# Two neighbouring stages of a macaron network: who issues the loads, and how often q is stored

## Chip, core, metric

The kernel runs on one core of a Trainium2 chip. The metric is the device time of one execution in microseconds; less is better. The core has a matrix engine (TensorE, PE in the rows), VectorE (DVE), ScalarE (ACT), GpSimd (POOL), and SyncE (SP), which here issues transfers. 16 DMA engines move the data. A transfer is issued by an engine's own instruction stream, in order.

## What is computed

Two layers over x of 2 x 2048 tokens by 256 features. The part that the change touches is the middle of the second layer: the result of a mixture of experts is added to x, and sparse attention follows.

```python
x = x + 0.5 * ffn(layernorm(x))                       # folded butterfly FFN
x = x + mamba(layernorm(x))                           # state space scan
x = x + 0.5 * ffn(layernorm(x))
x = x + 0.5 * moe(layernorm(x))                       # 8 experts, top 2
qkv = layernorm(x) @ w_qkv.T                          # 16 heads of 16
attn = softmax(where(mask, q @ k.T * 0.25, -inf))     # causal & (|i-j| <= 128 | j % 64 == 0)
x = x + (attn @ v) @ w_out.T
x = x + 0.5 * moe(layernorm(x))
```

## The kernel before

The program is a row of stages, each a block with its own instruction stream per engine and a barrier between one stage and the next. Two of them matter here.

**The qkv stage** (`qkv_block`) goes over 8 blocks of 512 tokens. For each block it loads `x` (512 KB) and the experts' two results per token, `got` (two transfers of 512 KB), into one of three buffers (`load`, L1835 to L1841). VectorE adds the results to x (`combine`, L1914) and normalises it; TensorE transposes it and multiplies it with the weights of q, k and v. Each factor of a product is split into a high and a low part of a reduced float type, and the products high x high, low x high and high x low are summed. ScalarE copies q to `qT`, takes the strided keys `kS`, and writes the high part of q and k (`high`, two buffers, L1949). VectorE writes the low part (`low`, L102). SP stores the new x (`store_x`, L1865) and then the parts of q and k to `q_parts` and `k_parts` in HBM (`store`, L1860), each transfer being 8 heads x 16 features x 512 tokens, 256 KB: for each of the two halves of the features, q goes out as high, low and high again, k as high and low. That is ten stores per block.

SP's order is written out by hand: x and got of block 0, the weights, block 1, zero pads for k; then for each block i the load of block i+2, the store of x of block i+1, and the ten stores of block i. A load waits until x of the block that had the buffer is stored (`x_stored`) and normalised. A store waits for `low`. ScalarE and VectorE, before they write `high` or `low` of block i, wait until the stores of block i-2 have landed (`stored`). In VectorE's order stand `combine` and the normalisation of block i+1, then the low parts and v of block i, then the low part of the transposed x of block i+1. ScalarE's order is: transposed x of block i, then the copies of q and k of block i. The stage ends when all stores have landed (L1879).

**The attention stage** (`attend_block`) goes over 32 tiles of 128 queries. For each tile SP loads (`load_qk`, L2085 and L2088) the keys `Kw` and the queries `qz`, laid out so that one matmul sums high x high, low x low, low x high and high x low: on the 64 partitions of one of two heads the keys are high, low, high, low, and the queries high, low, low, high. It is because of the last two that q was stored as high, low, high: rows 16 to 48 of a head give low, high in one transfer. The loads of tile t+1 are issued when the scores of tile t-1 are done, and TensorE waits for them (`qk_in`) at the first scores of tile t+1. After tile 0's loads SP issues 16 small transfers (`vrows`) ahead of tile 1's.

Of the kernel before, what the change touches and what calls it, by code (L numbers as in the profile page):

```python
# [11 lines left out]
F32 = mybir.dt.float32  # L12
# [7 lines left out]
P = 128  # L20
BATCH, SEQ, D = 2, 2048, 256
TOK = BATCH * SEQ
KD = D // P
BLK = 512
NBLK = TOK // BLK
# [14 lines left out]
HEADS, HD = 16, 16  # L40
# [42 lines left out]
def tiles(dram, i, n=TPB):  # L83

    return dram[bass.ds(i * (n * P), n * P), :].rearrange("(j p) d -> p j d", p=P)
# [1716 lines left out]
def qkv_block(nc, g, a, qkv, x_in, done_dram, x_out, q_parts, k_parts):  # L1802
# [5 lines left out]
    with ExitStack() as ctx:  # L1808
        r = Room(nc, ctx, "qkv")
        _, xn, stat, mv, xT_ps, xT, s = ln_room(r)  # L1810
        NB = 3
# [20 lines left out]

        @block.sync
        def _(sp):
            def load(i):  # L1835
                if i >= NB:
                    sp.wait_ge(x_stored[i % NB], 16 * (i // NB))
                    sp.wait_ge(s["ln"], LN_OPS * (i - NB + 1))
                sp.dma_start(x[i % NB][:], tiles(x_in, i)).then_inc(x_loaded[i % NB], 16)
                for j in range(TOPK):  # L1840
                    sp.dma_start(got[i % NB][:, j], tiles(done_dram, j * NBLK + i)).then_inc(fetched[i % NB], 16)  # L1841

            load(0)
            for name, t in w.items():
                sp.dma_start(t[:], a[name].rearrange("(k p) n -> p k n", p=P)).then_inc(w_in, 16)
            load(1)
            for b in range(BATCH):
                for c in range(2 * D // P):
                    sp.dma_start(k_parts[c * P:(c + 1) * P, b * SPAD:b * SPAD + P],
                                 g["zeros"][:, 0:P]).then_inc(pad_stored, 16)  # L1850

            def store(i, b):

                for n, dram, pad, order in ((0, q_parts, 0, (high[i % 2], low[i % 2], high[i % 2])),
                                            (1, k_parts, (b + 1) * P, (high[i % 2], low[i % 2]))):
                    sp.wait_ge(qk_low, 2 * KD * i + (n + 1) * KD)
                    rows = dram.rearrange("(f h s d) t -> f s h d t", f=KD, s=len(order), d=HD)
                    for f in range(KD):
                        for j, part in enumerate(order):
                            sp.dma_start(rows[f, j][:, :, bass.ds(i * BLK + pad, BLK)], part[:, n * KD + f, :].bitcast(F32))\  # L1860
                                .then_inc(stored[n][i % 2], 16)

            def store_x(i):
                sp.wait_ge(combined, 16 * (i + 1))
                sp.dma_start(tiles(x_out, i), x[i % NB][:]).then_inc(x_stored[i % NB], 16)  # L1865

            store_x(0)
            for i in range(NBLK):
                if i + 2 < NBLK:
                    load(i + 2)  # L1870
                if i < LAST:
                    store_x(i + 1)
                store(i, i // BPB)
            for b in range(NB):
                sp.wait_ge(x_stored[b], 16 * len(range(b, NBLK, NB)))
            sp.wait_ge(pad_stored, 16 * BATCH * 2 * D // P)
            for n in range(2):
                for p in range(2):
                    sp.wait_ge(stored[n][p], 16 * NBLK // 2 * KD * (3 - n))  # L1879

        @block.gpsimd
        def _(pool):
# [8 lines left out]
        @block.vector  # L1891
        def _(dve):
            def lows(i):
                for m in range(2 * KD):
                    dve.wait_ge(qk_taken, 2 * KD * i + m + 1)
                    if i >= 2:
                        dve.wait_ge(stored[m // KD][i % 2], 16 * KD * (3 - m // KD) * (i // 2))
                    low_part(nc.vector, low[i % 2][:, m, :], qk_ps[m][:], high[i % 2][:, m, :]).then_inc(qk_low, 1)

            def take_v(i, b):  # L1900
                for m in range(NV):
                    dve.wait_ge(v_full, NV * i + m + 1)
                    nc.vector.tensor_copy(value_rows(qkv["v"])[:, bass.ds(i * TPB + (b + 1 + 2 * m), 2), :, 0:HD],
                                          v_ps[m][:].rearrange("p t (h d) -> p t h d", h=HEADS)).then_inc(v_taken, 1)

            def combine(i):
                dve.wait_ge(x_loaded[i % NB], 16 * (i // NB + 1))
                dve.wait_ge(fetched[i % NB], 16 * TOPK * (i // NB + 1))
                for j in range(TOPK):
                    if j:  # L1910
                        dve.wait_ge(combined, 16 * i + 8)
                    for c in range(TPB):
                        n = j * NT + i * TPB + c
                        nc.vector.scalar_tensor_tensor(  # L1914
                            out=x[i % NB][:, c, :], in0=got[i % NB][:, j, c, :], scalar=g["share"][:, n:n + 1],
                            in1=x[i % NB][:, c, :], op0=ALU.mult, op1=ALU.add).then_inc(combined, 2)

            combine(0)
            ln_vector(nc, dve, 0, x[0], xn, stat, mv, norm_sems)
            dve.wait_ge(w_high, 3)  # L1920
            for name, t in w.items():
                low_part(nc.vector, ws[name][1][:], t[:], ws[name][0][:]).then_inc(w_low, 1)
            ln_low(nc, dve, 0, xT, xT_ps, s)
            for i in range(LAST):
                combine(i + 1)
                ln_vector(nc, dve, i + 1, x[(i + 1) % NB], xn, stat, mv, norm_sems)
                lows(i)
                take_v(i, i // BPB)
                ln_low(nc, dve, i + 1, xT, xT_ps, s)
            lows(LAST)  # L1930
            take_v(LAST, 1)

        @block.scalar
        def _(act):
            def take_xT(i):
                ln_high(nc, act, i, xT, xT_ps, s, v_full, NV * i)

            def take_qk(i, b):

                for m in range(2 * KD):  # L1940
                    act.wait_ge(qk_full, 2 * KD * i + m + 1)
                    if m < KD:
                        nc.scalar.copy(qkv["qT"][:, m, bass.ds(i * BLK, BLK)], qk_ps[m][:])
                    else:
                        nc.scalar.copy(qkv["kS"][:, m - KD, bass.ds(i * (BLK // SPARSE), BLK // SPARSE)],
                                       qk_ps[m][:, 0:BLK:SPARSE])
                    if i >= 2:
                        act.wait_ge(stored[m // KD][i % 2], 16 * KD * (3 - m // KD) * (i // 2))
                    nc.scalar.copy(high[i % 2][:, m, :], qk_ps[m][:]).then_inc(qk_taken, 1)  # L1949

            act.wait_ge(w_in, 16 * 3)
            for name, t in w.items():
                nc.scalar.copy(ws[name][0][:], t[:]).then_inc(w_high, 1)
            take_xT(0)
            for i in range(LAST):
                take_qk(i, i // BPB)
                take_xT(i + 1)
            take_qk(LAST, 1)
# [33 lines left out]
def attend_block(nc, g, a, qkv, q_parts, k_parts, x_in, x_out):  # L1992
# [9 lines left out]
    with ExitStack() as ctx:  # L2002
# [40 lines left out]
        block = ctx.enter_context(nc.Block())  # L2043
        LAST = NT - 1
        N_IN = 7
        QK_IN = 16 * 8

        def wait(eng, name, value):

# [22 lines left out]
        def _(sp):  # L2072
# [6 lines left out]
            def load_qk(t, p, b):  # L2079
                wait(sp, "S_ready", NGR * (t - 1))  # L2080
                for o in range(2):
                    for half in range(2):
                        rows = slice(o * 64 + half * 32, o * 64 + half * 32 + 32)
                        k = k_parts.rearrange("(j o r) t -> o r j t", o=2, r=2 * HD)[o]
                        sp.dma_start(Kw[p][rows, :, :].bitcast(F32), k[:, :, bass.ds(t * P + b * P, W2)]).then_inc(qk_in[p], 16)  # L2085

                        q3 = q_parts.rearrange("(j o r) t -> o r j t", o=2, r=3 * HD)[o]
                        sp.dma_start(qz[p][rows, :, o, :].bitcast(F32), q3[half * HD:half * HD + 2 * HD, :, bass.ds(t * P, P)])\  # L2088
                            .then_inc(qk_in[p], 16)

            sp.wait_ge(s["zeroed"], 2)
            load_qk(0, 0, 0)
# [361 lines left out]
def attention(nc, g, a, x_in, done_dram, x_mid, x_out):  # L2454

    with ExitStack() as ctx:
        r = Room(nc, ctx, "qkv_out")
        qkv = dict(qT=r.sb("qT", [P, KD, TOK]), kS=r.sb("kS", [P, KD, BATCH * NSTR]),
                   v=r.sb("v", [P, BATCH * (QT + 1) * VROW + STRIP - VW]))
        q_parts = nc.dram_tensor("q_parts", (3 * D, TOK), F32).ap()  # L2460
        k_parts = nc.dram_tensor("k_parts", (2 * D, BATCH * SPAD), F32).ap()
        qkv_block(nc, g, a, qkv, x_in, done_dram, x_mid, q_parts, k_parts)
        attend_block(nc, g, a, qkv, q_parts, k_parts, x_mid, x_out)
# [112 lines left out]
```

## Time and profile before

| | us |
|---|---|
| median of 3 runs | 3322.34 (3321.98 to 3333.99) |
| profiled execution, its own time | 3325.79 |
| span of that execution | 3324.0 |
| qkv stage in it | about 2045 to 2212 |
| attention stage | about 2212 to 2783 |

The rows further down come from this one execution. Times in them are microseconds from the start of the span. A row of a timeline is: start, duration, engine, line, operation, output <- inputs, count; in square brackets the idle time of the engine ahead of it and what ended that. SPq and ACTq are the transfer-issuing streams of SyncE and ScalarE; the duration of such a row is that of the issue, not of the transfer.

### The profile page before, as it was taken

The numbers are of one execution on the slowest core, as the hardware profiler recorded it, in microseconds if no ns is written. First come the engines' busy times: TensorE is split into PE (matmuls) and PEld (weight loads), VectorE is DVE, ScalarE is ACT, GpSimd is POOL, SyncE is SP. The second block draws the span as 40 slices with busy tenths as digits, with TensorE's granted clock in tenths as the row PEclk, the third lists the DMA queues.
The fourth block names the chain that finished last, engine by engine and source line by source line (L and its number), as shares of the span: only waits on it lengthen the run. The fifth ranks groups of instructions, "written<-read, shape, count | busy, mean of one in ns | idle before, by whom it ended". The sixth has DMA issues, their size and how long they took to land. (4 is left out here: it accounts for less than half of the span.)

```text
span 3324.0 us, 54445 instructions
## 1 busy us (share of the span) xinstructions
PE 2661.3 (80%) x20624; PEld 2182.6 (66%) x20624; DVE 1957.9 (59%) x3154; ACT 1728.6 (52%) x3182; POOL 1382.8 (42%) x744
## 2 busy tenths in 40 slices
PE   0499867888899888798499996648888887499993
PEld 0398644566666556697479996536666666389992
DVE  8754416888888889554633333646666665533333
ACT  0443427898888988442154442225555553154540
POOL 8110007988888987111076771000000001267750
PEclk9699888999999999898599998879999996599996
DMA  6111634332233330213333323765555555323216
GB/s 245 51 44 33 190 112 78 85 78 63 56 78 90 78 68 25 70 45 114 134 105 103 99 69 98 250 195 112 107 108 108 111 111 182 100 84 104 95 52 210
DMA packets 280768, 344.02 MB, mean 103 GB/s; under 512 B 29939, under 2 KB 222325, under 8 KB 277844
## 3 DMA queue, kind: packets, MB, share of 16 engines
q1 hardware_dynamic: 264020, 304.97, 33.9%
q0 software_dynamic: 12288, 31.60, 2.9%
q10 hardware_dynamic: 4224, 4.19, 0.4%
q8 instruction: 162, 2.65, 0.3%
q14 instruction: 74, 0.61, 0.1%
HBM read 234.37 MB, written 108.02 MB: 103 GB/s over the span
## 5 line engine op out<-in xcount | busy, mean ns | idle before, releaser
L912 POOL TENSOR_TENSOR mam_dBu<-mam_Bq,mam_dtu 128x1024 f32<-128x1024 f32 x256 | 603.1, 2386 | 37.4 <-DVE mam_h L1073 21.4
L1073 DVE TENSOR_TENSOR_SCAN mam_h<-mam_dA_ps,mam_h_last,mam_dBu 128x512 f32<-128x512 f32 x384 | 466.1, 1267 | 63.8 <-ACT mam_dA_ps L972 40.8
L1170 PE MATMUL mam_hT_ps<-g_ident,mam_h 128*128 128x128 f32 x2048 | 331.9, 298 | 73.0 <-ACT mam_hT L985 70.3
L1170 PEld LDWEIGHTS mam_hT_ps<-g_ident,mam_h 128*128 128x128 f32 x2048 | 273.3, 196 | 162.9 <-ACT mam_hT L985 117.7
L972 ACT ACTIVATE mam_dA_ps<-mam_dt,g_neg_A 128x512 f32<-128x512 f32 x512 | 364.5, 712 | 18.9 <-DVE mam_h L1073 17.6
L1692 ACT ACTIVATE expert_hid_high<-expert_h_ps,expert_b 128x512 fp32r<-128x512 f32 x256 | 176.4, 689 | 352.7 <-PE expert_h_ps L98 326.4
L985 ACT COPY mam_hT<-mam_hT_ps 128x512 f32<-128x512 f32 x512 | 307.4, 601 | 63.7 <-PE mam_hT_ps L1170 63.5
L102 DVE TENSOR_TENSOR expert_hid_low<-expert_h_ps,expert_hid_high 128x512 fp32r<-128x512 f32 x256 | 177.1, 692 | 233.1 <-ACT expert_h_ps L1692 233.1
L1318 POOL TENSOR_TENSOR route_rstd<-route_mv,g_minus_half 128x4 f32<-128x4 f32 x16 | 19.4, 1214 | 676.7 <-DVE route_mv L1334 676.7
L2248 ACT ACTIVATE att_probs<-att_S_ps,att_shift 128x256 f32<-128x256 f32 x512 | 201.0, 476 | 189.3 <-DVE att_shift L2156 185.6
L96 PE MATMUL expert_y_ps<-expert_w_high,expert_hid_high 128*128 128x256 f32 x1024 | 285.6, 279 | 0.0
L97 PE MATMUL expert_y_ps<-expert_w_high,expert_hid_low 128*128 128x256 f32 x1024 | 283.1, 277 | 0.0
L98 PE MATMUL expert_y_ps<-expert_w_low,expert_hid_high 128*128 128x256 f32 x1024 | 282.9, 276 | 0.0
L1611 POOL DMA_INDIRECT done<-expert_y,g_send x128 | 127.5, 996 | 219.1 <-DVE expert_y L1725 204.8
L96 PE MATMUL expert_h_ps<-expert_xT_high,expert_w_high 128*128 128x512 f32 x512 | 202.2, 395 | 7.6 <-DVE expert_xT_low L102 7.6
L98 PE MATMUL expert_h_ps<-expert_xT_low,expert_w_high 128*128 128x512 f32 x512 | 203.7, 398 | 0.0
L97 PE MATMUL expert_h_ps<-expert_xT_high,expert_w_low 128*128 128x512 f32 x512 | 203.1, 397 | 0.0
L2152 DVE TENSOR_REDUCE att_top_w<-att_S_ps 128x4 f32<-128x1024 f32 x128 | 156.8, 1225 | 75.2 <-PE att_S_ps L2323 74.6
L1601 POOL DMA_INDIRECT expert_x<-rows,g_fetch x128 | 131.9, 1030 | 163.4 <-issue 96.4
L1725 DVE TENSOR_TENSOR expert_y<-expert_y_ps,expert_b 128x256 f32<-128x256 f32 x128 | 54.5, 425 | 239.9 <-PE expert_y_ps L98 239.9
L97 PEld LDWEIGHTS expert_y_ps<-expert_w_high,expert_hid_low 128*128 128x128 f32 x1024 | 192.5, 188 | 0.1
L98 PEld LDWEIGHTS expert_y_ps<-expert_w_low,expert_hid_high 128*128 128x128 f32 x1024 | 192.4, 188 | 0.0
(310 smaller groups left out, 6823.4 us busy)
## 6 DMA issues: line engine op xcount, KB each, us to landing
mam_Bq<-bc_T SPq DMA_DIRECT2D x32, 1024.0 KB, 13.3
att_Kw<-k_parts SPq DMA_DIRECT2D x128, 256.0 KB, 4.8
proj_T<-inp_o SPq DMA_DIRECT2D x16, 1024.0 KB, 5.9
done<-g_zeros SPq DMA_DIRECT2D x32, 512.0 KB, 8.2
expert_w<-in_fc_T_dram SPq DMA_DIRECT2D x16, 1024.0 KB, 5.0
expert_w<-in_fc_dram SPq DMA_DIRECT2D x16, 1024.0 KB, 5.9
att_qz<-q_parts SPq DMA_DIRECT2D x128, 128.0 KB, 5.1
mam_hs<-proj_T SPq DMA_DIRECT2D x8, 1030.0 KB, 6.1
```

Source lines behind the costliest of these rows:

```text
L96: nc.tensor.matmul(out, lhs[0], rhs[0], start=start, stop=False)
L97: nc.tensor.matmul(out, lhs[1], rhs[0], start=False, stop=False)
L98: return nc.tensor.matmul(out, lhs[0], rhs[1], start=False, stop=stop)
L102: return engine.tensor_tensor(low, x, high.bitcast(F32), ALU.subtract)
L912: nc.gpsimd.tensor_tensor(dBu[b // 2 % NB][:], Bq[q][:, m:m + 2, :], dtu[:, k:k + 1, :].to_broadcast([P, 2, BLK]), ALU.mult)\
L972: nc.scalar.activation(dA_ps[b % NA][:], dt[c % 2][:, k, :], ACT.Exp, scale=g["neg_A"][:, k, st:st + 1]).then_inc(s["dA_ready"], 1)
L985: nc.scalar.copy(hT[e % NT_][:], hT_ps[e % NP][:]).then_inc(s["hT_taken"], 1)
L1073: nc.vector.tensor_tensor_scan(h[U % NH][:, m, :], dA_ps[b % NA][:], dBu[b // 2 % NB][:, m % 2, :], first, ALU.mult, ALU.add).then_inc(s[" ...
L1170: t = nc.tensor.transpose(hT_ps[e % NP][:, j * P:(j + 1) * P], flat[:, tile * QS + j::NTB], g["ident"][:])
L1692: nc.scalar.activation(h, h_ps[n % NHP][:], ACT.Relu, bias=b1[e % 2][:, m:m + 1], scale=1.0)\
L2152: nc.vector.tensor_reduce(top_w[:, h], S_ps[gr % 2][:], AX.X, ALU.max).then_inc(s["tops"], 1)
L2248: nc.scalar.activation(probs[gr][:, h, :], S_ps[gr % 2][:, h, :], ACT.Exp, bias=shift[:, hh:hh + 1], scale=0.25).then_inc(s["exp_done"], 1)
```

## The change

It has three parts. In the qkv stage the loads of x and got move from SP to ScalarE; the high part of q is stored once; and in the attention stage q's swapped rows are read by two transfers of 16 rows where one of 32 rows read them.

```diff
@@ qkv_block, sync
-            def load(i):
-                if i >= NB:
-                    sp.wait_ge(x_stored[i % NB], 16 * (i // NB))
-                    sp.wait_ge(s["ln"], LN_OPS * (i - NB + 1))
-                sp.dma_start(x[i % NB][:], tiles(x_in, i)).then_inc(x_loaded[i % NB], 16)
-                for j in range(TOPK):
-                    sp.dma_start(got[i % NB][:, j], tiles(done_dram, j * NBLK + i)).then_inc(fetched[i % NB], 16)
-
-            load(0)
             for name, t in w.items():
                 sp.dma_start(t[:], a[name].rearrange("(k p) n -> p k n", p=P)).then_inc(w_in, 16)
-            load(1)
...
-                for n, dram, pad, order in ((0, q_parts, 0, (high[i % 2], low[i % 2], high[i % 2])),
-                                            (1, k_parts, (b + 1) * P, (high[i % 2], low[i % 2]))):
+                for n, dram, pad in ((0, q_parts, 0), (1, k_parts, (b + 1) * P)):
...
-                        for j, part in enumerate(order):
+                        for j, part in enumerate((high[i % 2], low[i % 2])):
...
-                if i + 2 < NBLK:
-                    load(i + 2)
@@ qkv_block, scalar: the same load(i), with act for sp
+            load(0)
+            load(1)
             act.wait_ge(w_in, 16 * 3)
...
             take_xT(0)
             for i in range(LAST):
+                if i + 2 < NBLK:
+                    load(i + 2)
                 take_qk(i, i // BPB)
                 take_xT(i + 1)
@@ attend_block, load_qk
-                        q3 = q_parts.rearrange("(j o r) t -> o r j t", o=2, r=3 * HD)[o]
-                        sp.dma_start(qz[p][rows, :, o, :].bitcast(F32), q3[half * HD:half * HD + 2 * HD, :, bass.ds(t * P, P)])\
-                            .then_inc(qk_in[p], 16)
+                    q2 = q_parts.rearrange("(j o r) t -> o r j t", o=2, r=2 * HD)[o]
+                    for to, fr, n in ((0, 0, 2 * HD), (2 * HD, HD, HD), (3 * HD, 0, HD)):
+                        sp.dma_start(qz[p][o * 64 + to:o * 64 + to + n, :, o, :].bitcast(F32),
+                                     q2[fr:fr + n, :, bass.ds(t * P, P)]).then_inc(qk_in[p], 16)
```

The counts that the waits compare with follow (`stored` of q two per half instead of three, `QK_IN` ten instead of eight), and `q_parts` has 2 x 256 rows instead of 3 x 256.

What SP issues in one steady block of the qkv stage, before: a load (x, then got twice), the store of x, and ten stores (`high` and `low` are the parts of q and k).

```order
L1839 DMA qkv_x<-x 128x4x256
L1841 DMA qkv_got<-done 128x4x256 x2
L1865 DMA x<-qkv_x 128x4x256
L1860 DMA q_parts<-qkv_high 8x16x512
L1860 DMA q_parts<-qkv_low 8x16x512
L1860 DMA q_parts<-qkv_high 8x16x512 x2
L1860 DMA q_parts<-qkv_low 8x16x512
L1860 DMA q_parts<-qkv_high 8x16x512
L1860 DMA k_parts<-qkv_high 8x16x512
L1860 DMA k_parts<-qkv_low 8x16x512
L1860 DMA k_parts<-qkv_high 8x16x512
L1860 DMA k_parts<-qkv_low 8x16x512
```

And now, in the same place:

```order
L1854 DMA x<-qkv_x 128x4x256
L1849 DMA q_parts<-qkv_high 8x16x512
L1849 DMA q_parts<-qkv_low 8x16x512
L1849 DMA q_parts<-qkv_high 8x16x512
L1849 DMA q_parts<-qkv_low 8x16x512
L1849 DMA k_parts<-qkv_high 8x16x512
L1849 DMA k_parts<-qkv_low 8x16x512
L1849 DMA k_parts<-qkv_high 8x16x512
L1849 DMA k_parts<-qkv_low 8x16x512
```

14 transfers on SP became nine: three loads are gone from it and two stores of the high part of q.

What ScalarE does between two transposed blocks now; ahead of the change its stream had the same rows without the two of L1942 and L1944.

```order
L151 CAST qkv_xT_high<-qkv_xT_ps 128x512 x2
L1942 DMA qkv_x<-x 128x4x256
L1944 DMA qkv_got<-done 128x4x256 x2
L1930 COPY qkv_out_qT<-qkv_qk_ps 128x512
L1936 CAST qkv_high<-qkv_qk_ps 128x512
L1930 COPY qkv_out_qT<-qkv_qk_ps 128x512
L1936 CAST qkv_high<-qkv_qk_ps 128x512
L1932 COPY qkv_out_kS<-qkv_qk_ps 128x8
L1936 CAST qkv_high<-qkv_qk_ps 128x512
L1932 COPY qkv_out_kS<-qkv_qk_ps 128x8
L1936 CAST qkv_high<-qkv_qk_ps 128x512
```

The three issues, with their two waits from block 3 on, stand between the transposed x and the first copy of q.

What SP issues for one tile of the attention stage, before:

```order
L2085 DMA att_Kw<-k_parts 32x8x256
L2088 DMA att_qz<-q_parts 32x8x128
L2085 DMA att_Kw<-k_parts 32x8x256
L2088 DMA att_qz<-q_parts 32x8x128
L2085 DMA att_Kw<-k_parts 32x8x256
L2088 DMA att_qz<-q_parts 32x8x128
L2085 DMA att_Kw<-k_parts 32x8x256
L2088 DMA att_qz<-q_parts 32x8x128
```

And now:

```order
L2084 DMA att_Kw<-k_parts 32x8x256 x2
L2088 DMA att_qz<-q_parts 32x8x128
L2088 DMA att_qz<-q_parts 16x8x128 x2
L2084 DMA att_Kw<-k_parts 32x8x256 x2
L2088 DMA att_qz<-q_parts 32x8x128
L2088 DMA att_qz<-q_parts 16x8x128 x2
```

Eight transfers became ten with the same bytes, and the keys of one half of the heads now go ahead of their queries.

## Rows read from the trace of the kernel before

**Rows 1.** Windows: stretch, its length, busy us per engine, TensorE clock, DMA share, GB/s.
```profile
2076.00:2211.00 135.00, 82.20 (x395) 68.58 (x393) 76.21 (x191) 32.04 (x70) 6.04 (x6) 0.78 0.66 237
...
2197.00:2210.00 13.00, 0.00 (x0) 0.00 (x0) 0.00 (x0) 0.00 (x0) 0.00 (x0) 0.58 0.52 203
3280.00:3290.00 10.00, 0.00 (x0) 0.00 (x0) 7.02 (x18) 0.00 (x0) 0.00 (x0) 0.50 1.09 361
...
2232.00:2247.00 15.00, 10.77 (x109) 8.22 (x107) 10.55 (x23) 8.79 (x23) 0.00 (x0) 1.00 1.15 200
```

**Rows 2.** VectorE's timeline, qkv stage: the first operation of five blocks.
```profile
2052.82 3.45 DVE L1914 SCALAR_TENSOR_TENSOR qkv_x<-qkv_got,g_share,qkv_x 128x256 f32<-128x256 f32 x8 [13.35 <-DMA qkv_got<-done]
...
2066.05 3.44 DVE L1914 SCALAR_TENSOR_TENSOR qkv_x<-qkv_got,g_share,qkv_x 128x256 f32<-128x256 f32 x8
...
2078.83 3.45 DVE L1914 SCALAR_TENSOR_TENSOR qkv_x<-qkv_got,g_share,qkv_x 128x256 f32<-128x256 f32 x8
...
2134.04 3.45 DVE L1914 SCALAR_TENSOR_TENSOR qkv_x<-qkv_got,g_share,qkv_x 128x256 f32<-128x256 f32 x8 [5.49 <-DMA qkv_got<-done]
...
2152.32 3.45 DVE L1914 SCALAR_TENSOR_TENSOR qkv_x<-qkv_got,g_share,qkv_x 128x256 f32<-128x256 f32 x8 [5.41 <-DMA qkv_got<-done]
```

**Rows 3.** Groups by line, VectorE, 2078 to 2195: busy, mean ns, idle before.
```profile
L1914 DVE SCALAR_TENSOR_TENSOR qkv_x<-qkv_got,g_share,qkv_x 128x256 f32<-128x256 f32 x48 | 20.1, 481 | 28.1 <-DMA qkv_got<-done 27.5
```

**Rows 4.** SP's timeline: first store, load of block 3, last store, next stage.
```profile
2075.36 0.77 SPq L1860 DMA_DIRECT2D q_parts<-qkv_high  x1
...
2087.03 1.08 SPq L1839 DMA_DIRECT2D qkv_x<-x  x1
...
2200.81 0.61 SPq L1860 DMA_DIRECT2D k_parts<-qkv_low  x1
2212.51 0.36 SPq L2077 DMA_DIRECT2D att_hmask<-in_hmask_dram  x1
```

**Rows 5.** The view of transfers, 2076 to 2211: all packets, then two kinds.
```profile
DMA packets 21959, 31.98 MB, mean 237 GB/s; under 512 B 974, under 2 KB 11726, under 8 KB 21958
...
q_parts<-qkv_high SPq DMA_DIRECT2D x32, 256.0 KB
...
q_parts<-qkv_low SPq DMA_DIRECT2D x16, 256.0 KB
```

**Rows 6.** ScalarE's timeline: the first copy of q in an early and a later block.
```profile
2093.55 0.59 ACT L1943 COPY qkv_out_qT<-qkv_qk_ps 128x512 f32<-128x512 f32 x1 [2.73 <-PE qkv_qk_ps L98]
...
2150.00 0.59 ACT L1943 COPY qkv_out_qT<-qkv_qk_ps 128x512 f32<-128x512 f32 x1 [5.99 <-PE qkv_qk_ps L98]
```

**Rows 7.** SP's timeline, start of the qkv stage.
```profile
2045.21 0.37 SPq L1839 DMA_DIRECT2D qkv_x<-x  x1
2045.62 1.06 SPq L1841 DMA_DIRECT2D qkv_got<-done  x2
...
2048.00 0.46 SPq L1845 DMA_DIRECT2D qkv_wv_T<-in_wv_T_dram  x1
...
2052.17 4.92 SPq L1849 DMA_DIRECT2D k_parts<-g_zeros  x8
```

**Rows 8.** SP's timeline in attention: tiles 0, 1 and a later one.
```profile
2219.43 0.45 SPq L2088 DMA_DIRECT2D att_qz<-q_parts  x1
...
2230.67 0.43 SPq L2085 DMA_DIRECT2D att_Kw<-k_parts  x1
2231.14 0.45 SPq L2088 DMA_DIRECT2D att_qz<-q_parts  x1
...
2409.38 0.32 SPq L2088 DMA_DIRECT2D att_qz<-q_parts  x1
```

**Rows 9.** TensorE's timeline: the first scores of tiles 0, 1 and a later one.
```profile
2226.38 0.61 PE L2319 MATMUL att_S_ps<-att_wmask,att_identb 128*128 128x512 bf16 x1 [3.83 <-DMA att_qz<-q_parts]
...
2241.03 0.39 PE L2319 MATMUL att_S_ps<-att_wmask,att_identb 128*128 128x512 bf16 x1 [2.23 <-DMA att_qz<-q_parts]
...
2425.79 0.38 PE L2319 MATMUL att_S_ps<-att_wmask,att_identb 128*128 128x512 bf16 x1
```

**Rows 10.** The page's DMA issues: count, KB each, median us to landing.
```profile
att_qz<-q_parts SPq DMA_DIRECT2D x128, 128.0 KB, 5.1
```

More of the change, by code:

```diff
@@ L1852, in store @@
             def store(i, b):
-                for n, dram, pad, order in ((0, q_parts, 0, (high[i % 2], low[i % 2], high[i % 2])),
-                                            (1, k_parts, (b + 1) * P, (high[i % 2], low[i % 2]))):
+                for n, dram, pad in ((0, q_parts, 0), (1, k_parts, (b + 1) * P)):
                     sp.wait_ge(qk_low, 2 * KD * i + (n + 1) * KD)
-                    rows = dram.rearrange("(f h s d) t -> f s h d t", f=KD, s=len(order), d=HD)
+                    rows = dram.rearrange("(f h s d) t -> f s h d t", f=KD, s=2, d=HD)
                     for f in range(KD):
-                        for j, part in enumerate(order):
+                        for j, part in enumerate((high[i % 2], low[i % 2])):
                             sp.dma_start(rows[f, j][:, :, bass.ds(i * BLK + pad, BLK)], part[:, n * KD + f, :].bitcast(F32))\
@@ L1878, in _ @@
                 for p in range(2):
-                    sp.wait_ge(stored[n][p], 16 * NBLK // 2 * KD * (3 - n))
+                    sp.wait_ge(stored[n][p], 16 * NBLK // 2 * KD * 2)
         @block.gpsimd
@@ L1896, in lows @@
                     if i >= 2:
-                        dve.wait_ge(stored[m // KD][i % 2], 16 * KD * (3 - m // KD) * (i // 2))
+                        dve.wait_ge(stored[m // KD][i % 2], 16 * KD * 2 * (i // 2))
                     low_part(nc.vector, low[i % 2][:, m, :], qk_ps[m][:], high[i % 2][:, m, :]).then_inc(qk_low, 1)
@@ L1947, in take_qk, with load @@
                     if i >= 2:
-                        act.wait_ge(stored[m // KD][i % 2], 16 * KD * (3 - m // KD) * (i // 2))
+                        act.wait_ge(stored[m // KD][i % 2], 16 * KD * 2 * (i // 2))
                     nc.scalar.copy(high[i % 2][:, m, :], qk_ps[m][:]).then_inc(qk_taken, 1)
+            def load(i):
+                if i >= NB:
+                    act.wait_ge(x_stored[i % NB], 16 * (i // NB))
+                    act.wait_ge(s["ln"], LN_OPS * (i - NB + 1))
+                act.dma_start(x[i % NB][:], tiles(x_in, i)).then_inc(x_loaded[i % NB], 16)
+                for j in range(TOPK):
+                    act.dma_start(got[i % NB][:, j], tiles(done_dram, j * NBLK + i)).then_inc(fetched[i % NB], 16)
+            load(0)
+            load(1)
             act.wait_ge(w_in, 16 * 3)
@@ L2045, in attend_block @@
         N_IN = 7
-        QK_IN = 16 * 8
+        QK_IN = 16 * 10
         def wait(eng, name, value):
@@ L2459, in attention @@
                    v=r.sb("v", [P, BATCH * (QT + 1) * VROW + STRIP - VW]))
-        q_parts = nc.dram_tensor("q_parts", (3 * D, TOK), F32).ap()
+        q_parts = nc.dram_tensor("q_parts", (2 * D, TOK), F32).ap()
         k_parts = nc.dram_tensor("k_parts", (2 * D, BATCH * SPAD), F32).ap()
```

## The prediction

> **What bounds the kernel now.** The change touches two neighbouring stages, so I read only those. I read the windows view first, then VectorE's timeline, then the queue of SyncE (SP), then the transfers counted by kind.
>
> In the windows view [rows 1] the qkv stage (2046 to 2211 us) has TensorE busy for 82 of 135 us and VectorE for 76 of 135. Neither is the bound. The DMA column is the one to see. While only stores of q and k are under way (2197 to 2210, every other engine idle) it reads a share of 0.52 at 203 GB/s, and it stays there to the end. In the combine stage, whose transfers are 128 rows wide, it reads 1.09 at 361 GB/s. So a q or k store keeps half of the 16 DMA engines fully busy and leaves the other half idle. One store is 256 KB, or 262,144 B; at 203 GB/s that is 1.29 us.
>
> The Trainium skill ("DMA: Bandwidth & Descriptors", section on why a DMA increments its semaphore by 16) says how many engines a transfer gets: the largest number up to 16 that divides the slowest dimension of both sides, and the lowest-numbered ones. A store of shape 8x16x512 would get eight, always the same eight; the share of 0.52 agrees.
>
> VectorE's timeline [rows 2] shows the result. While its rows are there in time, one block of 512 tokens takes 12.78 us (2066.05 to 2078.83). From the third block on, the combine step waits some 5.4 us in every block for `qkv_got`, and a block takes 18.28 us (2134.04 to 2152.32). Five such waits and a tiny one make 27.5 us [rows 3]. SP issues without a pause; x and got of block 3 go out only at 2087.03, behind all stores of block 0 [rows 4].
>
> Is it SP's order or the eight engines? Count the work after the first store [rows 5]: 32 + 16 + 16 + 16 = 80 stores of q and k (the row with x16 stands for three), 80 x 1.29 = 103.3 us on the eight engines. The rest is 31.98 - 20.97 = 11.01 MB, spread over all 16, at 361 GB/s 30.5 us. The sum is 133.8 us. The stretch itself, from the first store's issue at 2075.36 to the opening of the next stage at 2212.51 [rows 4], is 137.2 us. The 3.4 us between them are the first data's start and the last landing. The eight engines are hardly ever free, and the stage ends when they have drained: SP issues its last store at 2200.81, and 11.7 us pass until the opening. A block alone gives 10 x 1.29 + 2.10 MB / 361 GB/s = 18.7 us against the 18.28 read.
>
> **The change part by part.**
> *One q store less per half of features.* Two stores per block go, 16 in all: 16 x 1.29 = 20.7 us less work on the eight engines. This is on the path: -20.7.
>
> *Loads on ScalarE's queue.* They no longer stand behind the stores in SP's order, but they pass through the same engines with the same bytes. The drained total does not change by it. Does anything new run dry? A block now needs 8 x 1.29 + 5.8 = 16.1 us of the eight engines, and VectorE's own pace is 12.78 us, so computing runs ahead and the stores always queue. A load issued at the start of a block's work is needed one block later. It is 1.57 MB in rows of 1 KB, 96 per engine, 4.4 us at 361 GB/s. If they take turns with rows of stores (2 KB each, 16 per store and engine), 96/16 x 1.29 = 7.7 us of stores come in between; 12.1 us in all, less than the block. VectorE's waits on `qkv_got` therefore mostly go, and waits on stored q and k (`high`, `low` free again) take their place. The small gaps of the drain may close: 0 to -1; I take -0.5.
>
> The Trainium skill ("DMA: Bandwidth & Descriptors", rules for kernel authors) speaks against this half of the change: spreading transfers over issuing engines does not help bandwidth and only saves issue time. By it this part is worth nothing; a reading that credits it with all of VectorE's waits would give 27.5 us. The trace agrees with the rule as far as 133.8 of 137.2 us goes.
>
> *What ScalarE pays.* Each load is three issues in its own stream, ahead of the copies of q and k. With an empty queue they take 0.37 + 1.06 = 1.4 us [rows 7]. ScalarE sits idle in that place for 2.7 us at the fastest and 6.0 in the usual block [rows 6]. It also waits there for `x_stored` of block i-1; that store stands right behind the stores of block i-3, whose landing VectorE and ScalarE have already waited for, so about 2 us at most. The sum, 3.4, is inside 6.0; it is beyond 2.7, but that is an early block, where no such wait exists yet. Cost 0; what is queued behind it are the copies that feed `low` and the stores, and its cover is the backlog of stores.
>
> *The start.* Before, block 0 had the queue first, then the weights, block 1, the zero pads. Now ScalarE issues block 0 while SP issues weights and pads. If the queues take turns, block 0 lands later by up to the 0.79 MB of weights (2.2 us at 361 GB/s) and part of the pads (0.39 MB of 0.52, 1.1 us): 0 to 3.3 us. VectorE starts on that landing (2052.82 [rows 2]) and runs on without slack to the first store, so it moves the whole drain. I take +2.5, nearer to full turns, since the issues coincide (2045.21 to 2048.0 [rows 7]).
>
> *Attention, start.* Ten transfers per tile instead of eight, same bytes. An issue takes 0.45 to 0.49 us [rows 8]. At tile 0 the queue is full, so the matmul's start at 2226.38, after a wait of 3.83 us, follows the data and not the issue; at tile 1 (2241.03, wait 2.23 [rows 9]) the issue start moves by two issues, 0.98 us. Bounds 0 (hidden by a queue at a share of 1.15 [rows 1]) and 4 x 0.49 = 2.0; I take +1.0.
>
> *Attention, rest.* In a later tile the last load is issued at 2409.38 [rows 8], lands 5.1 us later [rows 10] and is needed at 2425.79 [rows 9]: 11 us of cover against 1 us of issues. Cost 0 in 30 tiles; without the cover it would be 0.98 x 30 = 29 us.
>
> **Sum**: -20.7 - 0.5 + 2.5 + 1.0 = -17.7 us. The profiled execution took 3325.8 us (span 3324.0), so it would become 3308.1. The median of the runs shown is 3322.3, 3.5 lower than the profiled one, which gives 3304.6; I say 3305.
>
> **The rivals.**
> *A. The loads were the limit.* With two queues the engines mix better than a sum says, and VectorE runs near its 12.78 us. Then all of the 27.5 us of waits go, about 3296. For it: VectorE waits for nothing but loads. Against: the drain, 113.1 us of work from the first store on (2075.4 + 2.5), cannot end before 2191. Chance 10%.
>
> *B. Less than the sum.* Loads and stores that take turns leave VectorE waiting for rows again (say 2 us in five blocks), the start costs its 3.3 and attention its 2.0. From -20.7 that leaves -5 to -13 (with one half to two us per block), or 3309 to 3317. For it: loads are needed only some 4 us after they would land. Against: a backlog of a whole block hides such waits from the drain. Chance 20%.
>
> *C. Slower: ScalarE stands behind `x_stored`.* The x store is in SP's order behind the eight stores of a block. If ScalarE waits there for a whole block's drain, 16.1 us where 6.0 are idle, its copies come 10.1 us late in each of the five loads that have this wait, and the backlog of stores that should cover them runs out: 50.5 + 3.3 + 2.0 - 20.7 = +35, about 3357. It decides from a wait of some 10 us on (20.7 over five, plus the cover of 6.0). Against: the stores ahead of that x store are those of block i-3, two blocks older. Chance 4%.
>
> *D. It does not do what it says.* The drain is set by something that 16 stores less don't shorten, for example the pace of VectorE behind late loads. Then 0 to -3, about 3321. Chance 5%.
>
> **How the numbers follow.** The forecast has 61%, with its own range of 3300 (both small costs at 0) to 3308. A change of this kernel can be told from none from about 0.5% on, 16.6 us, which is 3305.7; the forecast stands just beyond, and some 42 of its 61 points lie there. Faster: 42 + 10 = 52%. Same: 19 + 20 (B) + 5 (D) = 44%. Slower: C, 4%. The range takes in the forecast, half of A and most of B: 3297 to 3317.
>
> **What would show it.** In the changed kernel's windows: a share of about 0.52 in the tail of the stage and hardly less than that anywhere from the first store on. 64 stores of q and k, and 116 us from the first store's issue to the opening of attention (137.2 now), which comes at about 2194. The steady block on VectorE 15.7 to 16.1 us, its idle time ahead of `qkv_low` and no longer ahead of `qkv_x`. The first combine at 2054 to 2056. ScalarE's copies no later than VectorE's work asks. In attention, waits for `att_qz` at tiles 0 and 1 alone. A tail at a share below 0.5, gaps between stores, a block under 14 us or loads waited for in every block would each prove a step wrong.

## The result and the profile after

| | before | changed |
|---|---|---|
| median of 20 runs, us | 3324.29 (3321.00 to 3333.99) | 3317.64 (3309.97 to 3328.95) |
| profiled execution, us | 3325.79 | 3319.96 |
| stage's first load to first combine | 7.6 | 10.0 |
| first store's issue to opening of attention ("the drain") | 137.2 | 126.3 |
| attention, to the next stage's first load | 570.8 | 573.6 |

The ratio is 0.9978, 95% interval 0.997 to 0.9987: a gain of 7 us where 19 were forecast (3305; range 3297 to 3317), small but clear of no change. The three terms of the traced executions make 2.4 - 10.9 + 2.8 = -5.7 us, the whole of their -5.8. So the question is why a drain that should have lost 21 us lost 11.

VectorE's timeline of the changed kernel, the first operation of each block, against [rows 2]:

```profile
2054.93 3.46 DVE L1901 SCALAR_TENSOR_TENSOR qkv_x<-qkv_got,g_share,qkv_x 128x256 f32<-128x256 f32 x8 [15.76 <-DMA qkv_got<-done]
2068.16 3.44 DVE L1901 SCALAR_TENSOR_TENSOR qkv_x<-qkv_got,g_share,qkv_x 128x256 f32<-128x256 f32 x8
2081.93 3.44 DVE L1901 SCALAR_TENSOR_TENSOR qkv_x<-qkv_got,g_share,qkv_x 128x256 f32<-128x256 f32 x8
2099.09 3.45 DVE L1901 SCALAR_TENSOR_TENSOR qkv_x<-qkv_got,g_share,qkv_x 128x256 f32<-128x256 f32 x8 [4.30 <-DMA qkv_got<-done]
2111.87 3.45 DVE L1901 SCALAR_TENSOR_TENSOR qkv_x<-qkv_got,g_share,qkv_x 128x256 f32<-128x256 f32 x8
...
2138.59 3.44 DVE L1901 SCALAR_TENSOR_TENSOR qkv_x<-qkv_got,g_share,qkv_x 128x256 f32<-128x256 f32 x8
2155.30 3.44 DVE L1901 SCALAR_TENSOR_TENSOR qkv_x<-qkv_got,g_share,qkv_x 128x256 f32<-128x256 f32 x8
```

The waits for `qkv_got` are gone but for one of 4.3 us. Before, they were 27.5 us [rows 3]. VectorE starts its eighth and last block at 2155.30; before, the block that started at 2152.32 was the seventh. The stage profits much less. What it waits for now stands in the view of waits, 2078 to 2204 (total, times, longest):

```profile
ACT qkv_high L1936 <- DMA k_parts<-qkv_low: 15.5, 4, 6.1
DVE qkv_low L102 <- ACT qkv_high L1936: 15.0, 5, 5.0
...
DVE qkv_x L1901 <- DMA qkv_got<-done: 4.3, 1, 4.3
```

ScalarE waits for landed stores of k, and VectorE for ScalarE. The stores' landing is the limit, as forecast. SP's timeline shows the first store, the last one and the next stage, against [rows 4]:

```profile
2077.47 0.77 SPq L1849 DMA_DIRECT2D q_parts<-qkv_high  x1
...
2193.35 1.21 SPq L1849 DMA_DIRECT2D k_parts<-qkv_low  x1
2203.72 0.36 SPq L2076 DMA_DIRECT2D att_hmask<-in_hmask_dram  x1
```

The windows (columns as in [rows 1]) tell how the engines drained:

```profile
2078.00:2203.00 125.00, 76.30 (x406) 64.75 (x405) 76.16 (x192) 31.34 (x70) 6.04 (x6) 0.81 0.66 222
2164.00:2168.00 4.00, 2.87 (x26) 2.63 (x24) 3.87 (x7) 1.50 (x3) 0.00 (x0) 1.00 0.49 148
2174.00:2176.00 2.00, 2.00 (x18) 1.96 (x17) 0.74 (x2) 0.37 (x2) 0.00 (x0) 1.00 0.52 150
2186.00:2196.00 10.00, 0.00 (x0) 0.00 (x0) 0.00 (x0) 0.00 (x0) 0.00 (x0) 0.50 0.53 204
2198.00:2200.00 2.00, 0.00 (x0) 0.00 (x0) 0.00 (x0) 0.00 (x0) 0.00 (x0) 0.50 0.24 90
2200.00:2202.00 2.00, 0.00 (x0) 0.00 (x0) 0.00 (x0) 0.00 (x0) 0.00 (x0) 0.50 0.07 26
```

Two things are new. There are thin stretches, where the share is nearly that of eight busy engines (0.49 to 0.52) and 148 to 150 GB/s move instead of 204. And the end is ragged: a share of 0.24, then 0.07, about one engine of 16, in the last four microseconds. The kernel before holds its 0.52 nearly to the end and then falls off within two microseconds. The same windows for it:

```profile
2208.00:2210.00 2.00, 0.00 (x0) 0.00 (x0) 0.00 (x0) 0.00 (x0) 0.00 (x0) 0.50 0.52 200
2210.00:2212.00 2.00, 0.00 (x0) 0.00 (x0) 0.00 (x0) 0.00 (x0) 0.00 (x0) 0.50 0.18 70
```

What is under way in a thin stretch? The view of transfers says it for 2164 to 2168, and for 2186 to 2196:

```profile
q1 hardware_dynamic: 314, 0.59, 48.6%
```

```profile
q1 hardware_dynamic: 1055, 2.04, 52.6%
```

Only SP's queue (q1) is moving in both; ScalarE's loads run on q10 and are absent. The single packets of the trace show what is slow. In the second stretch all 996 packets of 2 KB take 84 ns. In the first 264 of 285 take about as long (90 ns at most), but 17 take more than 150 ns, the longest 872. So in a thin stretch packets are not slower in general: a few hang.

TensorE's first waits in attention, tiles 0 and 1, against 3.83 and 2.23 of [rows 9]:

```profile
2218.31 0.99 PE L2323 MATMUL att_S_ps<-att_Kw,att_qz 128*128 128x256 f32 x2 [4.73 <-DMA att_qz<-q_parts]
2233.98 0.58 PE L2323 MATMUL att_S_ps<-att_Kw,att_qz 128*128 128x256 f32 x2 [3.30 <-DMA att_qz<-q_parts]
```

### The profile page after: what moved, and what is told of

It reads as the page before. It is cut to its first block and busy times, and to the rows that moved or that the text cites. A ratio compares the mean times of both kernels' runs of the same rounds, so it can differ in the third digit from the quotient of the medians.

```text
span 3318.2 us, 54482 instructions
## 1 busy us (share of the span) xinstructions
PE 2656.3 (80%) x20561; PEld 2180.9 (66%) x20624; DVE 1957.7 (59%) x3154; ACT 1726.0 (52%) x3182; POOL 1382.8 (42%) x744
```

## The experiments

The kernel before was timed beside each group of runs: 3325.5, 3327.3, 3326.5 and 3325.8 us. Each entry gives the median, the ratio to before with its interval, and from its trace the drain as in the table above.

**Which part does what?** First, the changed kernel with `load` back in SP's order as it was:

```diff
+            load(0)
             for name, t in w.items():
                 sp.dma_start(t[:], ...).then_inc(w_in, 16)
+            load(1)
...
             for i in range(NBLK):
+                if i + 2 < NBLK:
+                    load(i + 2)
```

> The changed kernel with the loads of x and got back on SP, in the old order; q's high part stored once and attention's two transfers for the swapped rows stay. Theory 1 (second queue): the drain of the qkv stage gave back about 10 us of its 20.7 because loads on a queue of their own put the DMA engines out of step. Then this kernel has the whole 20.7: the stretch from the first store's issue to the opening of attention is 116 to 118 us (137.2 before, 126.3 in the changed kernel), the start is that of before, and the time is 16 to 19 us under before. Theory 2 (two buffers): the 10 us are lost because with 16 stores less ScalarE and SP wait for each other over high and low. Then this kernel loses them as well: 124 to 127 us, and 8 to 11 us under before.

3311.2 us, 0.9954 (0.994 to 0.9967), drain 117.2. SP's timeline, then two windows of its end:

```profile
2077.99 0.77 SPq L1859 DMA_DIRECT2D q_parts<-qkv_high  x1
2195.22 0.36 SPq L2076 DMA_DIRECT2D att_hmask<-in_hmask_dram  x1
```

```profile
2078.00:2194.00 116.00, 81.04 (x400) 67.73 (x398) 76.81 (x192) 31.82 (x70) 6.04 (x6) 0.83 0.69 240
2192.00:2194.00 2.00, 0.00 (x0) 0.00 (x0) 0.00 (x0) 0.00 (x0) 0.00 (x0) 0.50 0.48 186
```

The 16 stores are worth about what was forecast: the drain is 19.9 us shorter (20.7 said). VectorE waits 3.0 to 3.3 us for `qkv_got` in every block here, five times, and this kernel is the faster one.

Second, the kernel before with `load` moved to ScalarE and nothing else.

> The kernel before with only its loads of x and got moved to ScalarE; ten stores per block as before. Theory 1: slower than before by 8 to 14 us (10 in the drain, 2 at the start), with engines out of step at the end of the drain: a tail of some us at a DMA share of about 0.07. Theory 2: slower by the start's 2 us alone, the stretch of the stores 136 to 138 us.

3333.2 us, 1.003 (1.0018 to 1.0043). The part that looks like the cure for 27.5 us of waits makes the kernel slower by itself. In its trace the first combine comes 2.5 us later after the first load, and the drain is 137.6 against 137.2: with ten stores per block the move costs the drain nothing. This execution is 7.4 us longer than the traced one of the kernel before, and the two terms make 2.9 of it. Of the rest 2.2 lie ahead of the stage's first load, 1.0 in attention, whose reads are as before, and 1.3 behind attention, all outside what the move touches. Why the median of 12 executions is 7.7 us higher is therefore not shown beyond these 2.9.

Third, the kernel before with three transfers for q per half where one of them takes the third copy of the rows.

> The kernel before, q still stored three times, but attention reads q's swapped rows in two transfers of 16 rows and the keys of a half of the heads ahead of its queries. The qkv stage is unchanged. As predicted: attention 1 us longer (0 to 2), 570.8 us before. What the changed kernel's trace reads: 2.8 us longer, at tiles 0 and 1. If the cost is real and not of the trace, 2.5 to 3 us here; if it hangs on how the drain ends, under 1.5.

3328.3 us, 1.0005 (0.9996 to 1.0014); attention 572.0 us against 570.8. A cost of about 1 us is possible and not shown: the interval takes in no change, and attention took 571.8 us where the loads alone were moved and its reads were as before.

**Is the changed kernel's drain an accident?** The changed kernel again, and later the one with stores once again.

> The changed kernel once more beside the others, on their chip, for its spread and a second trace. Theory 1: its times spread by over 10 us, as engines fall out of step by chance, and the stretch of the stores is between 120 and 130 us; theory 2: the same stretch as in the first trace, 126.3, within 1 us.

3319.8 us, 0.9976 (0.9965 to 0.9988), drain 129.1.

> The kernel with q's high part stored once and the loads still on SP, a second time: its first trace had a drain of 117.2 us and its median was 3311.2. Theory that the loads' move costs the time in the drain whatever the execution: drain 116 to 120 again, median 3308 to 3313. Theory that the drain only varies from execution to execution: anything from 117 to 129 us, and a median nearer to the changed kernel's 3318.

3310.3 us, 0.9953 (0.9934 to 0.9971), drain 117.0. The drain with the loads on SP repeats to 0.3 us; with them on ScalarE it is 9 to 12 us longer, twice.

The packets of 2 KB (8192 in each of these drains) tell the two kernels apart in the same way. With the loads on SP 97 and 96 of them took over 150 ns; in the changed kernel it was 201 and 316. And from 3 us after the first store on, fewer than eight packets of all sizes were in flight at once for 1.6 and 1.1 us with the loads on SP, for 10.3 and 10.8 us in the changed kernel. Where the loads alone were moved, with ten stores per block, it is 86 packets of 10,240 and 1.7 us, as in the kernel before (69 and 1.8).

**Do the buffers of `high` and `low` couple the engines?** Three buffers each in the changed kernel (`i % 3` for `i % 2`, the counts of `stored` to match).

> The changed kernel with three buffers of high and low for two, so that ScalarE and VectorE wait for stored q and k one block later. If the lost 10 us come from these waits (ScalarE waited 18 and 27 us for them in two traces, SP then 19 us for low), the stretch shrinks from 126 to 129 to about 117 and the time by 8 to 10 us. If they come from the second queue, stretch and time stay as they are, within 3 us.

3313.5 us, 0.9964 (0.9949 to 0.9979), drain 123.3. The drain is 3 to 6 us shorter than in the changed kernel's two traces. In this one ScalarE waits for no stored rows at all, and the drain is still 6 us above 117. So its waits in the view above are at most a part of the loss; the intervals of the two kernels' times overlap, so that even this part is not certain.

**Is it the second queue?** One queue, as in the kernel with stores once, but SP issues the load of block i+3 between the q and the k stores of block i (and that of block 2 ahead of block 0's stores).

```diff
+                    if n == 0 and between is not None:
+                        load(between)
...
-                store(i, i // BPB)
+                store(i, i // BPB, i + 3 if i + 3 < NBLK else None)
```

> One queue, loads early: as stores_once_only, but SP issues the load of block i+3 between the q and the k stores of block i, ahead of the place where it stood. VectorE then gets its rows in time without a second queue. If the drain is what counts (the prediction's step), VectorE's waits on got (15.5 us in five blocks of stores_once_only) go and the time stays: stretch of the stores 116 to 118 us, time within 2 us of stores_once_only. If asking for rows early is what lengthens the drain in the changed kernel (computing runs ahead, high and low are waited for), the stretch grows to 122 to 128 here too. If only the second queue does, it doesn't.

3327.6 us, 1.000 (0.9991 to 1.0009), drain 133.7. One queue, the same transfers, and 16.5 us more than with the loads ahead of all stores of a block. The thin stretches are there:

```profile
2110.00:2114.00 4.00, 4.00 (x28) 3.64 (x27) 2.77 (x13) 1.64 (x5) 1.01 (x1) 1.00 0.51 134
2182.00:2190.00 8.00, 4.81 (x33) 4.25 (x31) 3.46 (x5) 1.73 (x5) 0.00 (x0) 1.00 0.48 136
```

So a second queue isn't needed for the loss. The packets agree: 330 of 8192 over 150 ns, and 14.3 us with fewer than eight in flight. Asking earlier did not bring the rows earlier either: VectorE waits 20.4 us for `qkv_got`, where it was 15.5.

**Is later better?** The changed kernel with the load of block i+2 behind ScalarE's copies of block i.

```diff
-                if i + 2 < NBLK:
-                    load(i + 2)
                 take_qk(i, i // BPB)
+                if i + 2 < NBLK:
+                    load(i + 2)
```

> The changed kernel, but ScalarE issues the load of block i+2 behind its copies of q and k of block i and not ahead of them, so each load goes out some 4 us or more later, still on its own queue. Theory that the moment counts (loads that run beside stores they need not run beside): the drain shortens towards that of the loads behind the stores on one queue, 118 to 123 us, time 8 to 3 us under the changed kernel. Theory that the second queue itself costs: drain 124 to 131 as in the changed kernel, time within 3 us of it. If VectorE gets its rows too late instead, its waits for the experts' results come back at over 3 us per block.

3322.8 us, 0.9988 (0.9978 to 0.9999), drain 118.8 in a trace that was the fastest of its 12 executions. With the loads on their own queue this drain is within 2 us of the one with the loads on SP, although block 2's load, issued at 2074.97, just ahead of the first store, falls into it as well.

> The changed kernel with the loads issued behind ScalarE's copies, a second time; its first trace, the fastest of twelve executions, had a drain of 118.8 us and its median was 3322.8. If that drain was a lucky one: 126 to 132 us in an execution at 3320 to 3326.

3331.4 us in the single execution of this run, drain 136.5. Here VectorE's timeline shows the loads too late, and a window shows the DMA engines all but idle meanwhile:

```profile
2143.45 3.45 DVE L1901 SCALAR_TENSOR_TENSOR qkv_x<-qkv_got,g_share,qkv_x 128x256 f32<-128x256 f32 x8 [11.40 <-DMA qkv_got<-done]
...
2181.10 3.45 DVE L1901 SCALAR_TENSOR_TENSOR qkv_x<-qkv_got,g_share,qkv_x 128x256 f32<-128x256 f32 x8 [11.53 <-DMA qkv_got<-done]
```

```profile
2150.00:2154.00 4.00, 1.97 (x8) 1.57 (x8) 3.85 (x9) 0.91 (x2) 0.12 (x1) 0.50 0.06 20
```

Two executions of one program are 17.7 us apart in the drain. But the long one is long mainly for another reason than the changed kernel's: VectorE waits 32.3 us for `qkv_got` (17.3 in the first trace), its results come late, and there is nothing to store. Late loads leave no margin, and why they came later in this execution is not shown.

**Do the addresses collide?** A row of `q_parts` is 16,384 bytes. 128 more columns in it, `(2 * D, TOK + P)`, in the changed kernel and in the one with the loads between.

> The changed kernel with 128 more columns in each row of q_parts (16,896 bytes a row where it was 16,384, a power of two); nothing else differs. In the changed kernel some stretches of the drain show a DMA share near 0.5 but only 140 to 177 GB/s, and the drain from the first store's issue to the opening of attention takes 126 to 129 us where the same stores without loads between them take 117. Theory that rows of q that lie a power of two apart collide in HBM with the loads: the thin stretches go, drain 117 to 121 us, time 8 to 5 us under the changed kernel. Theory that the pitch has nothing to do with it: drain 124 to 131, time within 3 us of the changed kernel.

3317.9 us, 0.9971 (0.9959 to 0.9982), drain 125.2.

> One queue, each load between the q and the k stores of a block, and 128 more columns in each row of q_parts. Without the extra columns the drain was 133.7 us. Pitch theory: 117 to 123 us. Other theory (placing the loads earlier is what costs, whatever the addresses): 130 to 136.

3327.4 us, 0.9999 (0.9988 to 1.001), drain 128.4 in a trace that was the fastest of its 12 executions. Both medians are those without the columns. The theory finds no support, for q's rows and the 512 bytes that were added; the second drain is 5.3 us shorter than without them, outside what either theory expected.

**The start.** SP waits for the results of block 0 (`sp.wait_ge(fetched[0], 16 * TOPK)`) before it issues weights and pads; two runs.

> The changed kernel, but SP waits until the experts' results of block 0 are there before it issues the weights and the zero pads. Theory that the weights and pads beside block 0 delay it: the first combine comes back to 7.0 to 7.8 us after the stage's start (10.0 in the changed kernel) and the time falls by 1 to 3 us, less if TensorE then waits for the weights. If ScalarE's queue itself is slower: still 9.5 to 10 us, time the same.

> The changed kernel with the weights held back until the experts' results of block 0 are there, a second time: the first had a median of 3309.5 with a trace at 3317.4, the slowest of its six. If holding back also shortens the drain: median 3306 to 3312 again and a drain of 115 to 120 us in an execution near the median. If it only restores the start: median 3314 to 3318, drain 124 to 130.

3309.5 us, 0.9946 (0.9931 to 0.9961), and 3316.4 us, 0.9962 (0.9948 to 0.9977). ScalarE's first load goes out at 2045.90 and 2044.55, the first combine starts at 2053.31 and 2052.11: 7.4 and 7.6 us, where the changed kernel has 10.0 and 9.8. The start's 2.2 to 2.4 us are the weights and pads beside block 0. The drains are 125.3 and 123.9: no cure for the rest. The two medians of one program lie 7 us apart, so neither measures what the wait is worth beyond the start.

**Are the eight engines the root?** Heads' high and low rows interleaved in HBM, so that a store is one transfer of 128 rows instead of 8 x 16; attention reads every second row for the swapped half. With the loads on ScalarE, and on SP:

```diff
-                    rows = dram.rearrange("(f h s d) t -> f s h d t", f=KD, s=2, d=HD)
+                    rows = dram.rearrange("(f p s) t -> f s p t", f=KD, s=2)
```

> The changed kernel with another layout of q_parts and k_parts: high and low alternate row by row, so that a store is 128 rows of 512 and not 8x16x512; the loads of attention take every second row for the swapped half. The sum over partitions is the same in another order. If a store is held by eight of sixteen engines (the prediction's reading of the share 0.52), a store now takes 0.73 us for 1.29, the DMA share in the stage's tail goes to about 1.05, the drain is no longer the bound, VectorE's 12.8 us per block is, and the time is 30 to 40 us under before. If the 0.52 has another reason (HBM writes, SBUF reads), the tail stays at 0.5 and the time is that of the changed kernel.

3291.2 us, 0.989 (0.9874 to 0.9905), drain 94.8.

> The same layout with the loads on SP in the old order. 8 stores and 4 other transfers per block are 11.6 us of all engines at 361 GB/s, under VectorE's 12.8 us. If it is only eight engines that make the old order late, this is as fast as the one with the loads on ScalarE, or 2 us faster by its start (the weights behind block 0). If the order on SP matters by itself, VectorE waits 1 to 3 us per block for got here, and this one is 5 to 15 us slower than the other.

3288.5 us, 0.9878 (0.9863 to 0.9892), drain 96.9: the fastest of all, 39 us under the kernel before timed beside it and some 23 under the one with stores once. Two of its windows, the whole drain and nearly its end, where only stores are under way, and VectorE's timeline:

```profile
2076.00:2171.00 95.00, 74.46 (x398) 63.33 (x396) 75.54 (x190) 31.75 (x70) 6.04 (x6) 0.91 0.84 291
2168.00:2170.00 2.00, 0.42 (x4) 0.22 (x2) 0.69 (x1) 0.00 (x0) 0.00 (x0) 1.00 1.02 380
```

```profile
2131.28 3.43 DVE L1913 SCALAR_TENSOR_TENSOR qkv_x<-qkv_got,g_share,qkv_x 128x256 f32<-128x256 f32 x8
2144.05 3.44 DVE L1913 SCALAR_TENSOR_TENSOR qkv_x<-qkv_got,g_share,qkv_x 128x256 f32<-128x256 f32 x8
```

At the end the share is 1.02, where stores of the other shape read 0.52; over the whole drain it is 0.84, where the kernel with stores once had 0.69. A block takes 12.77 us, VectorE's own pace: now it is VectorE that sets the stage. With such stores the loads' move costs the drain nothing (94.8 against 96.9, one trace each). So the move lengthened the drain with eight stores per block on half of the engines, and neither with ten such stores nor with stores of 128 rows. But with these the engines have slack: 537 of the 8192 packets of 2 KB took over 150 ns with the loads on ScalarE and 199 with them on SP, so slower packets come with the move here too, and VectorE's pace covers them.

The Trainium skill ("DMA: Bandwidth & Descriptors", section on why a DMA increments its semaphore by 16) would give a store of 128 rows all 16 engines. The windows agree: 1.02 against 0.52.

## Why the prediction was wrong, step by step

The sum was -17.7 us and the traced executions make -5.8. Of the 11.9 us between them 10.3 are missing in the drain (-21.2 forecast, -10.9 measured) and 1.8 in attention; the start came as forecast.

- **Eight engines bound the stage.** Right. Sixteen stores less shortened the drain by 19.9 us, and the same bytes in stores of 128 rows, over 16 engines, by another 20 (117.2 to 96.9).
- **One q store less, -20.7.** Right: -19.9 and -20.2 with this part and the split reads in two traces; 3311.2 and 3310.3 timed, -14 to -16, as attention was 2.8 and 3.5 us longer in the same traces.
- **"... they pass through the same engines with the same bytes. The drained total does not change by it"; -0.5.** This step failed. It holds with ten stores per block (137.6 against 137.2), and does not with the eight of the changed kernel. With the loads moved the drain was 126.3 and 129.1 us against 117.2 and 117.0: +9 to +12. The total was taken as bytes over a fixed rate, and neither factor held. In the windows over the whole drain the changed kernel moves 222 GB/s at a share of 0.66, the one with stores once 240 at 0.69. Per busy share that is 336 against 348 (3.5% longer packets, some 4 us of 125; they are the few that hang, 201 and 316 over 150 ns against 97 and 96), and the share itself is 4.5% lower (some 5.5 us: engines of the eight that stand idle while others work, 10 us with fewer than eight packets in flight against 1 to 2, the ragged end among them).
- **Why some packets hang and the engines fall out of step** is not settled. It does not need the second queue (133.7 us on one queue), a longer row pitch of q did not cure it, the buffers are at most a part (3 to 6 us), and where stores use all 16 engines the drain shows no loss, though slow packets are there too (537 and 199). One guess is that loads run over 16 engines and stores over eight, so that an engine of the eight has to do both, and the stores' landing waits for the last of them. No run isolates it. Two facts speak against it as the whole: the move did nothing to the drain with ten such stores per block, and in the thin stretch from 2164 to 2168 no load was under way.
- **VectorE's waits go, waits on stored rows take their place.** Right: 4.3 us left of 27.5, and 15.5 us on ScalarE for stores of k. But the block was to take 15.7 to 16.1 us; it takes 12.8 to 17.2, in the changed kernel's uneven order.
- **The start, +2.5.** Right: 2.4 and 2.2 in two traces, and gone when the weights wait.
- **Attention, +1.0.** Undersized in the changed kernel's first trace, by 1.8 us; a smaller part of the error, and near what executions differ by. The split alone took 1.2 more, the changed kernel's attention 2.8 and 0.8, that with stores once 2.8 and 3.5, and the kernel before with its reads untouched and the loads moved 1.0. The bound of 2.0 counted issues; the two first waits grew by 0.9 and 1.07 us, which makes 2.0, and the remaining 30 tiles were taken as free.
- **ScalarE pays nothing.** Mostly right: the idle of 2.7 to 6 us took up the issues but for one block, where the first copy of q waited 3.8 us (at 2084.98) and stood right behind the issues. The pair of issues for `got` took 1.1 us in an empty queue and up to 3.9 in a full one, more than the sum allowed. Whether this one late copy cost anything no run shows.
- **Rivals.** B comes nearest in number (3309 to 3317, measured 3317.6), and its main mechanism is not what happened: VectorE did not wait for rows again. A, C and D did not occur: the drain stayed the limit, ScalarE's longest wait for a landed store was 6.1 us, and 16 stores less did shorten the drain. By the rule of the Trainium skill that was weighed ("DMA: Bandwidth & Descriptors", rules for kernel authors: spreading over issuing engines does not help bandwidth) the move is worth nothing. The measurement says otherwise here: the medians put it at a loss of 6 to 10 us on stores over half of the engines, 2.5 of it the start, and at 2.7 us, near the start's cost, on stores of 128 rows (3291.2 against 3288.5).

Without the move the change is worth 14 to 16 us; with it 6 to 7.

## What to carry to other kernels

Read the share of the DMA engines before the waits. Here the wait for loads stood behind stores at a share of 0.5, and changing the stores' shape to 128 rows gave 23 us on top of the stores saved, where another queue for the loads gave a loss. When a drain is summed as bytes over a rate, the rate holds for one order of transfers; moving loads earlier among eight stores per block changed it by up to 14% (117 to 134 us with equal bytes). Take each part of a change out of the changed kernel, and also put it alone into the one before. Here the two disagree: the loads' move costs the drain nothing beside ten stores, and beside eight it takes back half of the 20 us that the saved stores gave.

## What the runs showed that was not expected

- Equal bytes on one queue in another order: 117.2 and 133.7 us. The DMA share reads about 0.5 in the thin stretches too (0.48 at 136 GB/s, 0.53 at 204), so a share says that engines are busy and not how much they move: the GB/s column has to be read beside it.
- A thin stretch is made of a few packets that hang (17 of 285 over 150 ns, up to 872) among others at their usual 84 ns, while no load is under way.
- The same program with late loads drained in 118.8 and in 136.5 us. One trace of such a kernel doesn't stand for its median (3322.8 of 3312.4 to 3332.6).
- A kernel in which a wait nearly vanished from VectorE (27.5 to 4.3 us) is slower than its sibling that keeps 15.5 us of it.
